# Keep-warm matmuls paced by the statistics of x, slots zeroed at the start, router on raw logits, and a new order of the work

### What does this kernel compute?

```python
x = x + attn_a(layernorm(x), ...)   # A: 16 heads of 8; RMS norm on q and k, softmax, output projection with bias
x = x + ffn(layernorm(x), ...)      # F: one shared expert and 8 routed experts
x = x + attn_b(layernorm(x), ...)   # B: 8 pairs of heads; rotary q and k, softmax of each, difference, RMS norm
x = x + ffn(layernorm(x), ...)      # H: the same weights as F

def ffn(x, gate_w, w1, w2, w3, w1s, w2s, w3s):
    logits = xt @ gate_w.T
    scores = softmax(logits, axis=1)
    top_scores, sel = top_k(scores, 2)
    # each token is scaled by its score, goes through its two experts, and the results are added:
    h = silu(xe @ w1[e]) * (xe @ w3[e]);  out_routed += h @ w2[e]
    out = (silu(xt @ w1s[0]) * (xt @ w3s[0])) @ w2s[0] + out_routed
```

### What does the change do?

Five things are done together.

1. At the start, TensorE ran 9 keep-warm matmuls, waited for x of sequence 0, ran 3, and then the 4 of the first step of the table `IDLE`. It now runs 8, waits for x and runs 1, waits for the statistics of x and runs 1, waits for their aggregate and runs 1, and then the 3 of the table.
2. The memsets that zero the padded slots of q, k and v for both sequences stand first on VectorE and GpSimd.
3. The router takes maximum, index and difference from the raw logits in PSUM. The step `lg_keep` is gone; the factor `rstd` is applied in the exponential instead, which becomes one instruction per half of the tokens. The bank of the logits is free once difference and index have been read.
4. The order of all steps is new.
5. The banks and the numbers of keep-warm matmuls ahead of steps are new.

```diff
-        "aggregate": ((5.33,), (8.63,)),
+        "aggregate": ((5.33,), (8.22,)),
...
-        "qkv_keep": ((8.11, 8.83), (12.47, 13.00)),
-        "fill_q": ((0.60,), (17.28,)),
+        "qkv_keep": ((8.42, 8.95), (12.61, 13.14)),
+        "fill_q": ((1.46,), (0.60,)),
...
-        "fill_k": ((8.44,), (14.71,)),
+        "fill_k": ((4.23,), (1.77,)),
...
-        "fill_v": ((6.87,), (15.60,)),
+        "fill_v": ((2.66,), (0.21,)),
...
-        "residual": ((116.23,), (125.89,)),
-        "store": ((116.71,), (126.37,)),
+        "residual": ((119.13,), (126.80,)),
+        "store": ((119.61,), (127.28,)),
...
-WARM_START, WARM_NORM = 9, 3
+WARM_START = 8
...
 IDLE = {
-    ("x_turn", "A", 0, 0): 4, ("project", "A", 0, 0): 1, ("x_turn", "A", 1, 0): 2, ("project", "A", 1, 0): 4,
-    ("k_turn", "A", 0, 0): 5, ("k_turn", "A", 0, 1): 1, ("q_turn", "A", 0, 0): 2, ("scores", "A", 0, 0): 1,
-    ("scores", "A", 0, 1): 1, ("values", "A", 0, 0): 4, ("values", "A", 0, 1): 1, ("x_turn", "F", 0, 0): 2,
-    ("maxima", "B", 0, 1): 1, ("x_turn", "B", 1, 0): 1, ("project", "B", 1, 0): 3, ("scores", "B", 0, 0): 1,
-    ("maxima", "B", 0, 3): 2, ("o_turn", "B", 0, 0): 1, ("maxima", "B", 1, 0): 1, ("values", "B", 0, 2): 1,
-    ("o_turn", "B", 0, 1): 2, ("m_turn", "B", 1, 0): 3, ("scores", "B", 1, 0): 4, ("a_turn", "B", 0, 0): 2,
+    ("x_turn", "A", 0, 0): 3, ("project", "A", 0, 0): 3, ("x_turn", "A", 1, 0): 3, ("project", "A", 1, 0): 4,
+    ("project", "A", 1, 1): 1, ("k_turn", "A", 0, 0): 4, ("q_turn", "A", 0, 0): 3, ("scores", "A", 0, 0): 3,
+    ("q_turn", "A", 0, 1): 3, ("k_turn", "A", 1, 1): 1, ("a_turn", "A", 0, 0): 1, ("maxima", "B", 0, 1): 3,
+    ("x_turn", "B", 1, 0): 2, ("project", "B", 1, 0): 1, ("scores", "B", 0, 0): 2, ("maxima", "B", 0, 3): 3,
+    ("q_turn", "B", 1, 1): 2, ("values", "B", 0, 2): 1, ("o_turn", "B", 0, 1): 1, ("m_turn", "B", 1, 0): 1,
+    ("scores", "B", 1, 0): 4, ("a_turn", "B", 0, 0): 2, ("logits", "H", 0, 0): 1,
 }
...
+            if name == "logits":
+                return shift_sb.upto(layer, s), idx_sb.upto(layer, s)
...
-                keep_warm(first, WARM_NORM)
+                keep_warm(first, 1)
+                for n in range(2):
+                    pe.wait_ge(*mv_sb.upto("A", 0, n + 1))
+                    keep_warm(first, 1)
...
                 def gate_exp(layer, s, i):
                     act.wait_ge(*shift_sb.upto(layer, s))
-                    act.activation(power[s][:], shifted[s][:], ACT.Exp).then_inc(pow_sb.of(s), 1)
+                    act.wait_ge(*rstd_sb.upto(layer, s, 1))
+                    for c in range(CHUNKS):
+                        ins = act.activation(power[s][:, c, :], shifted[s][:, c, :], ACT.Exp, scale=rstd[s][:, c:c + 1])
+                    ins.then_inc(pow_sb.of(s), 1)
...
-                def lg_keep(layer, s, i):
+                def logits_of(layer, s):
+                    return banks(("logits", layer, s, 0))[:, 0:CHUNKS * E].rearrange("p (c e) -> p c e", e=E)
+
+                def tops(layer, s, i):
+
                     dve.wait_ge(*lg_mm.upto(layer, s))
-                    of = banks(("logits", layer, s, 0))[:, 0:CHUNKS * E].rearrange("p (c e) -> p c e", e=E)
-                    dve.wait_ge(*rstd_sb.upto(layer, s, 1))
-                    for c in range(CHUNKS):
-                        ins = dve.tensor_scalar(lg[s][:, c, :], of[:, c, :], rstd[s][:, c:c + 1], None, ALU.mult)
-                    ins.then_inc(lg_sb.of(s), 1)
-
-                def tops(layer, s, i):
-
-                    dve.wait_ge(*lg_sb.upto(layer, s, 1))
-                    for c in range(CHUNKS):
-                        ins = dve.max(top[s][:, c, :], lg[s][:, c, :])
-                    ins.then_inc(lg_sb.of(s), 1)
+                    for c in range(CHUNKS):
+                        ins = dve.max(top[s][:, c, :], logits_of(layer, s)[:, c, :])
+                    ins.then_inc(top_sb.of(s), 1)
...
-                    dve.wait_ge(*lg_sb.upto(layer, s, 2))
-                    dve.tensor_tensor(shifted[s][:], lg[s][:], top[s][:, :, 0:1].broadcast_to([P, CHUNKS, E]),
+                    dve.wait_ge(*top_sb.upto(layer, s))
+                    dve.tensor_tensor(shifted[s][:], logits_of(layer, s), top[s][:, :, 0:1].broadcast_to([P, CHUNKS, E]),
...
-                        ins = dve.max_index(index[s][:, c, :], top[s][:, c, :], lg[s][:, c, :])
+                        ins = dve.max_index(index[s][:, c, :], top[s][:, c, :], logits_of(layer, s)[:, c, :])
```

More of the change, by code:

```diff
@@ L54 @@
         "stats": ((4.80,), (6.70,)),
-        "aggregate": ((5.33,), (8.63,)),
[L56 to L61, removed]
-        "qkv_keep": ((8.11, 8.83), (12.47, 13.00)),
-        "fill_q": ((0.60,), (17.28,)),
+        "aggregate": ((5.33,), (8.22,)),
+        "guard": ((6.02,), (9.48,)),
+        "rstd": ((6.25,), (10.08,)),
@@ L64 @@
+        "norm": ((5.63,), (9.69,)),
+        "x_turn": ((6.35,), (10.31,)),
+        "xt_keep": ((6.77,), (10.73,)),
+        "project": ((7.25, 7.90), (11.39, 12.25)),
+        "qkv_keep": ((8.42, 8.95), (12.61, 13.14)),
+        "fill_q": ((1.46,), (0.60,)),
         "identity_copy": ((6.09,), ()),
-        "fill_k": ((8.44,), (14.71,)),
+        "fill_k": ((4.23,), (1.77,)),
         "scales": ((7.12,), ()),
-        "shifts": ((9.82,), (18.57,)),
-        "lam_exp": ((57.94,), ()),
-        "lam": ((76.73,), ()),
@@ L70 @@
[L70 to L75, removed]
-        "fill_v": ((6.87,), (15.60,)),
[L77 to L99, removed]
+        "shifts": ((9.54,), (19.14,)),
@@ new lines @@
+        "lam_exp": ((46.05,), ()),
+        "lam": ((59.72,), ()),
+        "square": ((9.60, 9.92), (13.78, 14.11)),
+        "sums": ((10.08, 10.40), (14.22, 14.55)),
+        "root": ((10.52, 10.99), (14.91, 15.58)),
+        "over": ((11.08, 11.34), (17.91, 18.88)),
+        "rms": ((11.60, 11.93), (19.29, 19.62)),
+        "q_scale": ((10.73,), (17.56,)),
+        "fill_v": ((2.66,), (0.21,)),
+        "split": ((12.27, 13.66), (19.96, 20.30)),
+        "lo": ((12.78, 14.17), (20.65, 21.32)),
@@ new lines @@
+        "v_keep": ((14.85,), (26.50,)),
+        "bias": ((26.85,), (22.00,)),
+        "w_high": ((16.33,), (22.67,)),
+        "wo_scale": ((52.56,), ()),
+        "w_low": ((23.90,), (27.52,)),
+        "k_turn": ((13.76, 14.14), (22.43, 27.26)),
+        "kt_keep": ((14.43, 15.10), (24.31, 28.62)),
+        "q_turn": ((15.16, 17.71), (22.80, 23.61)),
+        "qt_keep": ((15.73, 18.28), (23.90, 26.43)),
+        "scores": ((16.53, 18.19, 20.10, 21.91), (25.99, 28.24, 30.37, 32.43)),
+        "exps": ((17.07, 17.97, 18.88, 19.78, 20.69, 21.59, 22.50, 23.40),
+                   (26.52, 27.42, 29.10, 30.00, 30.90, 31.81, 33.24, 34.15)),
@@ L100 @@
+        "values": ((19.10, 20.90, 24.07, 24.98), (29.37, 31.12, 32.96, 35.57)),
+        "ot_keep": ((20.65, 22.01, 25.18, 26.09), (30.48, 32.23, 34.07, 36.68)),
+        "o_turn": ((23.18, 26.61), (34.34, 37.28)),
+        "over_sums": ((24.50, 27.25), (36.24, 38.06)),
+        "tokens": ((24.79, 27.54), (37.08, 38.35)),
+        "a_turn": ((27.93,), (39.13,)),
+        "at_keep": ((28.35,), (39.55,)),
+        "out_project": ((28.84,), (40.27,)),
+        "residual": ((29.48,), (40.92,)),
     },
@@ L101 @@
     "F": {
[L102 to L139, removed]
@@ L140 @@
-        "residual": ((50.29,), (64.86,)),
+        "stats": ((29.94,), (41.37,)),
+        "aggregate": ((30.82,), (42.13,)),
+        "guard": ((34.40,), (44.94,)),
+        "rstd": ((34.63,), (45.17,)),
+        "norm": ((31.12,), (42.84,)),
+        "x_turn": ((32.12,), (43.72,)),
+        "xt_keep": ((32.98,), (46.38,)),
+        "high": ((32.72,), (44.14,)),
+        "low": ((33.51,), (46.90,)),
+        "logits": ((33.96,), (47.09,)),
+        "tops": ((34.57,), (47.70,)),
+        "shifted": ((35.35,), (48.10,)),
@@ new lines @@
+        "index": ((34.97,), (48.24,)),
+        "gate_exp": ((35.95,), (48.42,)),
+        "picks": ((35.49,), (48.69,)),
+        "masks": ((35.87,), (49.15,)),
+        "chosen": ((36.15,), (49.43,)),
+        "total": ((36.43,), (48.89,)),
+        "share": ((37.01,), (49.08,)),
+        "share_rstd": ((37.38,), (49.31,)),
+        "weights": ((37.29,), (49.63,)),
+        "gates": ((37.78,), (50.05,)),
+        "squares": ((37.98,), (51.69,)),
+        "up": ((34.77, 36.57, 37.72, 38.42, 39.57, 40.94, 42.09, 43.02, 44.61),
+                   (47.91, 50.62, 51.33, 52.03, 52.96, 55.41, 56.12, 57.71, 58.63)),
@@ new lines @@
+        "tanh": ((36.29, 38.18, 38.72, 40.08, 41.40, 41.94, 43.48, 44.67, 45.51),
+                   (48.81, 51.89, 52.43, 53.42, 53.96, 56.32, 59.10, 59.64, 60.18)),
+        "raised": ((37.44, 39.08, 39.41, 41.79, 43.23, 43.57, 45.00, 45.35, 46.20),
+                   (49.72, 52.83, 53.17, 54.10, 54.64, 56.99, 59.97, 60.94, 61.28)),
+        "hidden": ((38.56, 39.74, 40.26, 42.32, 43.90, 44.42, 45.68, 46.53, 47.05),
+                   (50.17, 53.50, 54.97, 56.46, 57.32, 59.20, 60.43, 61.61, 62.13)),
```

(127 more changed lines are left out.)

### What does the profiler show before the change?

The page is one execution under the profiler, slowest core; times in us unless marked ns, Lnnn a source line. Parts: engine busy times, 40 slices in busy tenths (PEclk is TensorE's granted clock), DMA queues, the critical chain, the costliest instruction groups (busy, mean ns, idle before and its releaser), DMA issues.

```text
span 131.4 us, 3323 instructions; the slowest of 8 cores (130.8 to 131.4 us)
## 1 busy us (share of the span) xinstructions
PE 120.5 (92%) x1126; PEld 90.0 (68%) x1126; DVE 105.2 (80%) x357; ACT 86.5 (66%) x200; POOL 45.1 (34%) x72
## 2 busy tenths in 40 slices
PE   6997979999999999999999699797899999999991
PEld 2344634665589999999964356343546899999990
DVE  3489999864589997899899993897837999979941
ACT  4014599979828954787616799813999595659750
POOL 1362696990500130255020243347133681500000
PEclk9999999999999999999999999999999999999999
DMA  3769910000000000000000000000000000001001
GB/s 105 162 192 247 276 68 5 0 0 5 0 0 7 0 0 2 0 5 0 0 0 5 0 2 0 5 0 0 0 5 5 0 5 0 0 0 44 3 0 40
DMA packets 1968, 3.91 MB, mean 30 GB/s; under 512 B 160, under 2 KB 1184, under 8 KB 1952
## 3 DMA queue, kind: packets, MB, share of 16 engines
q1 hardware_dynamic: 1664, 3.09, 8.4%
q10 hardware_dynamic: 288, 0.61, 2.1%
HBM read 3.44 MB, written 0.26 MB: 28 GB/s over the span
## 4 chain that ended last, share of the span: by engine, by line
PE 70%; DVE 10%; ACT 9%; issue 6%; POOL 2%; DVEq 0%; POOLq 0%; ACTq 0%
PE psum L678 11%; PE psum L512 9%; PE psum L606 8%; PE psum L658 7%; PE psum L660 6%; PE psum L659 6%; PE psum L668 6%; DVE qs L992 5%; ACT probs L752 5%; PE psum L593 3%; PE psum L537 3%; PE psum L543 2%; PE psum L617 2%; PE psum L636 2%; PE psum L573 2%
## 5 line engine op out<-in xcount | busy, mean ns | idle before, releaser
L752 ACT ACTIVATE probs<-psum 128x1024 f32<-128x1024 f32 x32 | 31.0, 1036 | 4.3 <-PE psum L593 4.2
L773 ACT ACTIVATE probs<-psum,half_gates 128x128 f32<-128x128 f32 x72 | 22.0, 369 | 10.8 <-PE psum L660 8.2
L512 PE MATMUL psum<-warm 128*128 128x512 bf16 x62 | 20.1, 431 | 4.0 <-DVE warm L895 1.2
L658 PE MATMUL psum<-w_hi,x_hi 128*128 128x256 f32 x72 | 22.5, 313 | 0.0
L1171 DVE SCALAR_TENSOR_TENSOR probs<-probs,half_squares,psum 128x128 f32<-128x128 f32 x72 | 21.0, 340 | 0.4
L992 DVE TENSOR_REDUCE qs<-psum 128x4 fp32r<-128x1024 f32 x16 | 19.0, 1220 | 1.9 <-PE psum L573 1.8
L678 PE MATMUL psum<-w,probs 128*128 128x128 f32 x144 | 20.2, 277 | 0.0
L815 POOL TENSOR_TENSOR rstd<-vare,minus_half 128x2 f32<-128x2 f32 x8 | 5.7, 718 | 42.1 <-DVE vare L924 42.1
L660 PE MATMUL psum<-w_hi,x_lo 128*128 128x256 f32 x72 | 20.1, 280 | 0.0
L659 PE MATMUL psum<-w_lo,x_hi 128*128 128x256 f32 x72 | 20.1, 279 | 0.0
L678 PEld LDWEIGHTS psum<-w,probs 128*128 128x128 f32 x144 | 18.0, 191 | 0.1
(11 more groups left out here) (119 smaller groups left out, 204.7 us busy)
## 6 DMA issues: line engine op xcount, KB each, us to landing
w<-in_w SPq DMA_DIRECT2D x3, 576.0 KB, 6.4
late<-in_late SPq DMA_DIRECT2D x1, 776.0 KB, 8.9
small<-in_small ACTq DMA_DIRECT2D x1, 344.0 KB, 5.6
front<-in_front ACTq DMA_DIRECT2D x1, 256.0 KB, 3.4
x<-in_x SPq DMA_DIRECT2D x2, 128.0 KB, 4.5
out<-x SPq DMA_DIRECT2D x2, 128.0 KB, 2.3
```

The lines of the kernel that those rows point to most:

```text
L512: pe.matmul(banks(step)[:, 0:512], warm[:, 0:P], warm[:], start=True, stop=True)
L658: pe.matmul(to_c, x_hi_c, hi, start=True, stop=False)
L752: act.activation(probs[s][:, 2 * (g % 4):2 * (g % 4) + 2, :, :].rearrange("p j c s -> p (j c s)"), banks(("scores", layer, s, g // 2), g % ...
L773: ins = act.activation(to[:, c, :], of[:, c, :], ACT.Tanh, scale=half_gates[s][:, c, e:e + 1])
```

### What were the times without the change?

| what | before |
|---|---|
| time, median of 3 runs | 133.5 us (133.37 to 133.69) |
| time of the profiled execution | 133.17 us |
| span of the slowest core in it | 131.4 us (cores 130.8 to 131.4) |
| busy: PE, DVE, ACT, POOL | 120.5, 105.2, 86.5, 45.1 us |
| granted clock of TensorE | 1.0 on all cores |
| chain that ended last | PE 70%, DVE 10%, ACT 9%, issue 6%, POOL 2% |
| keep-warm matmuls | 62, with 20.1 us busy; 8.9% of the chain |

### Faster or slower?

Slower: a run takes 1.8% more time than it did.

The changed kernel takes 136.2 us (median of 4 runs, 134.8 to 136.79) against 133.58 us; the ratio is 1.0183 with a 95% interval of 1.0104 to 1.0263. It is slower; whether by more than 2% the interval leaves open. The profiled execution took 134.8 us.

A forecast was written before the change was run, and what follows sets the result against it. The prediction took TensorE to bound the feed-forward stretches, waiting on others in attention B, and a VectorE and ScalarE chain to set the start. It summed 0.1 + 0.2 + 0.1 + 0.2 = 0.6 us off 133.5: 132.9 us, range 131.6 to 134.4.

The forecast's parts named there:

- The order: Attention B: a new sequence of steps can shorten only TensorE's 2.5 us idle there; 0.2 us gained, the least certain term.
- a way to the slower side: Attention B: holding sequence 1 back lengthens it by 0.9 us, other gains stay hidden; 134.4 us, chance of slower 0.31.
- The start: Before the first projection: two fewer keep-warm matmuls bring the first transpose forward about 0.8 us, but only 0.1 us arrives.
- the slots: Memsets, such as q's 0.91 us on VectorE at 18.34 us, move to when engines wait for x; 0.2 us gained.
- The router: Four routers: VectorE loses 1.4 us of scaling copies, ScalarE gains about one 0.23 us instruction each; 0.1 us gained in all.
- the gates come 0.2 us sooner: Routers: dropping the scaling copy and splitting the exponential yields gates some 0.2 us earlier, mostly while TensorE is full.

### Why was the prediction wrong?

The forecast was 132.9 us, between 131.6 and 134.4 us; measured were 136.2 us.

**The main cause: the clock of TensorE, for which the prediction's sum has no term.** It put the new numbers of keep-warm matmuls ahead of the steps of attention B at nothing and gave no reason. The change takes four of them from three of these steps, among them two of the three ahead of the transpose of the maxima of sequence 1, and TensorE is then idle for 1.26 us instead of 0.67 us while it waits for the rest of the maxima. On 14 of 32 cores, over 4 executions, the granted clock fell (its mean lay below 0.995); on core 1 of the profiled execution it read 0.60 from 92 to 96 us. With four of these matmuls put back and all else left as changed, the clock fell on 1 of 80 cores and the time was 134.52 us, 1.7 us less. Taking the same four from the kernel before cost it 2.2% (interval 0.9% to 3.6%), with the clock gone on 11 of 32 cores. That the total of keep-warm matmuls rose, from 62 to 63, and stayed at 22 in attention B, was no protection: these four count where they stand.

**The order: forecast as a gain of 0.2 us, it cost 1.0 us, with its banks and keep-warm numbers.** This step failed in its sign. It took the idle time of TensorE in attention B for all that a new order could change, and for something that it would shorten. On cores whose clock stayed, the time from the first exponential of A to the last residual is 110.98 us with the new start, the early memsets and the new router on the old order, and 111.98 us with the whole change. By the residuals, 0.93 us of what it loses against the kernel before is gone by the end of F, and as much already by the end of A of sequence 1. Why the order loses it there was read from traces and stays open. The prediction named a way to the slower side: the new order holds sequence 1 back by 0.9 us in attention B and nothing else shows, which gives 134.4 us. The size was nearly right and the place was not. That 134.4 us is close to the 134.52 us measured with the four matmuls put back is partly luck, as the gain of the start and the cost of the router, both left out there, nearly cancel; what lies above that is the clock.

**The start and the slots: forecast as gains of 0.1 and 0.2 us, measured as 0.4 us together.** Direction and about the size held: with the paced start and the early memsets alone, cores whose clock stayed had a median span of 130.7 us against 131.1 us. The reasoning did not. The prediction expected the 0.2 us where a memset of q's slots stood at 18 us, but behind the first exponential nothing was won (110.74 against 110.77 us): the whole gain lies ahead of it. And it took VectorE's chain of scales, which ended at 9.03 us on core 1, as fixed, so that an earlier transpose could give little. On that core the chain was long because GpSimd was zeroing slots beside it: the multiplication that makes the q scales took 1.19 us before and 0.23 us after, and the chain ended at 7.89 us. That holds for three of the eight cores of the profiled execution before (1.02 to 1.19 us); on the other five the multiplication took 0.23 to 0.30 us and the chain ended at 8.26 to 8.68 us. So the shorter instruction is a term that the sum lacks, but it is not the whole gain; how the rest divides was not separated.

**The router: forecast as a gain of 0.1 us, it cost 0.15 to 0.25 us.** VectorE was rid of its 1.4 us as counted, and ScalarE's part grew from 0.9 to 2.0 us, or 0.27 us a router, near the 0.23 us that the prediction used. What failed is the step that the gates come 0.2 us sooner: it set VectorE's gain of 0.35 us a router against ScalarE's loss of 0.23 us as if both lay on one path (and the difference is 0.12 us, not 0.2 us). In H of sequence 0 the exponential begins no sooner than before, as ScalarE is busy with exponentials of attention B, and it takes 0.52 us instead of 0.26 us, and VectorE waits 0.39 us for it. The router alone made the kernel slower by 0.5% (interval 0.2% to 0.8%). The clock is not the reason, as it fell on 5 of 80 cores against 14 of 200 in the kernel before, and executions in which no core lost it took 133.69 us against 133.43 us. That TensorE is full where the router works in F, and hides what it does there, was read rightly: counted from the first exponential, the residuals of F come when they came before.

Sum on cores whose clock stays: the start gives 0.4, the router takes 0.2 to 0.3 and the order takes 1.0 us, which is 0.8 to 0.9 us in all, as the spans show (131.2 to 132.0 us). The clock adds the rest on the slowest core: 1.7 us of the 2.6 us by which the medians differ.

### What carries over to other kernels?

Before taking keep-warm work away, list the waits of TensorE next to it and look at the clock afterwards on all cores and in several executions: one profile of one core can be clean while the median is set by another core. Judge a new order on cores whose clock stays, apart from the clock, and by when each part of the work ends on both sequences: what it wins on one can be lost on the other. Before counting a saving on one engine, look whether the next step of the chain waits for that engine or for another. And where VectorE's instructions look long, look at what GpSimd does in the same microsecond before taking their time as fixed.
